# Attention scores from stacked high and low parts of q, and the mix of V for two graphs in one block

### What does this kernel compute?

```python
x = _layernorm(x + L0(x, adj))     # adj @ x @ weight + bias
x = _layernorm(x + L1(x, adj))     # attention from node scores, elu
x = _layernorm(x + L2(x, adj))     # below
x = _layernorm(x + L3(x, adj))     # three gated steps

def L2(x, w_qkv, w_proj, b_proj, gamma, beta, mask):
    b, n, d = x.shape
    qkv = (x @ w_qkv).reshape(b, n, 3, H, hd).transpose(2, 0, 3, 1, 4)
    q, k, v = qkv[0], qkv[1], qkv[2]
    attn = jnp.einsum('bhnd,bhmd->bhnm', q, k) * scale
    attn = jnp.where(mask[None, None] == 0, -jnp.inf, attn)
    attn = jax.nn.softmax(attn, axis=-1)
    o = jnp.einsum('bhnm,bhmd->bhnd', attn, v).transpose(0, 2, 1, 3).reshape(b, n, d)
    o = o @ w_proj + b_proj
    return o + layernorm(o) * gamma + beta
```

### Which lines change?

The scores of four heads come from two matmul pairs of 256 columns, each for two heads. One stack holds the high part of q for heads 0 and 1 in partitions 0 to 63 and its low part in partitions 64 to 127; the other holds them for heads 2 and 3 the other way round. The block diagonal of K holds each head's K twice, 64 partitions apart, so it takes twice the DMAs. The mix of V writes two graphs into one bank, and its high and low parts are taken for two graphs at once. One-element memsets that stood behind some of VectorE's waits are gone. The orders of all engines but SyncE are new; of those, TensorE's is shown whole.

```diff
@@ -38,42 +38,42 @@
 
 
 TENSOR_ORDER = """
-    g_u5.5+0 m_x3t+1 c_y.1+3 g_a.0+1 g_a.1+1 m_x2t.0+2 m_x2t.1+2 g_turn.4+0 g_turn.5+0 c_out0.0+3 m_k.0+2
-    m_k.1+2 g_hu.0+1 c_out0.1+3 m_v.0+2 m_v.1+2 g_hu.1+1 m_q.0+2 m_q.1+2 g_r.0+1 c_x1t.0+3 g_r.1+1 c_x1t.1+3
-    m_score.0+2 m_score.1+2 g_v.0+1 g_z.0+1 m_score.2+2 m_score.3+2 g_v.1+1 c_h.0+3 c_h.1+3 g_u5.0+1
-    m_turn.0+2 m_turn.1+2 g_u5.1+1 m_mix.0+2 g_z.1+1 g_turn.0+1 c_h.2+3 m_score.4+2 c_h.3+3 m_score.5+2
-    g_a.2+1 m_turn.2+2 g_turn.1+1 c_s2+3 g_hu.2+1 g_a.3+1 m_turn.3+2 g_hu.3+1 m_mix.1+2 g_r.2+1 g_r.3+1
-    m_score.6+2 m_score.7+2 g_z.2+1 m_turn.4+2 g_v.2+1 m_turn.5+2 g_v.3+1 c_et+3 g_u5.2+1 m_mix.2+2 c_hp.0+3
-    g_u5.3+1 g_z.3+1 m_turn.6+2 m_turn.7+2 g_turn.2+1 c_hp.1+3 m_mix.3+2 g_turn.3+1 g_a.4+1 g_a.5+1
-    m_proj.0+2 m_proj.1+2 g_hu.4+1 g_hu.5+1 c_y.0+4 g_r.4+1 g_r.5+1 g_v.5+1 g_v.4+1 g_z.4+1 g_z.5+1 g_u5.4+1
+    g_u5.5+0 g_z.5+0 m_x3t+1 g_a.0+1 c_out0.0+3 m_x2t.0+2 m_x2t.1+2 g_a.1+1 g_turn.4+0 g_turn.5+0 c_out0.1+3
+    m_k.0+2 m_k.1+2 g_hu.0+1 m_v.0+2 m_v.1+2 m_q.0+2 m_q.1+2 g_hu.1+1 g_r.0+1 c_x1t.0+3 g_r.1+1 c_x1t.1+3
+    m_score.0+2 m_score.1+2 g_v.0+1 m_score.2+2 g_v.1+1 m_score.3+2 g_z.0+1 c_h.0+3 g_u5.0+1 g_u5.1+1
+    g_z.1+1 c_h.1+3 m_turn.0+2 m_turn.1+2 c_h.2+3 c_h.3+3 g_turn.0+1 m_turn.2+2 m_turn.3+2 c_s2+3 g_a.2+1
+    g_turn.1+1 m_mix.0+2 g_hu.2+1 g_a.3+1 m_score.4+2 g_hu.3+1 m_score.5+2 m_score.6+2 g_r.2+1 g_r.3+1
+    c_et+3 g_v.3+1 m_score.7+2 g_v.2+1 g_u5.2+1 g_z.2+1 m_turn.4+2 g_u5.3+1 m_turn.5+2 c_hp.0+3 g_z.3+1
+    m_turn.6+2 m_turn.7+2 g_turn.2+1 c_hp.1+3 m_mix.1+2 g_a.4+1 g_turn.3+1 c_y.0+4 m_proj.0+2 g_a.5+1
+    m_proj.1+2 g_hu.4+1 g_r.4+1 g_hu.5+1 g_r.5+1 g_v.4+1 g_v.5+1 g_z.4+1 c_y.1+4 g_u5.4+1
 """
 SCALAR_ORDER = """
...
 VECTOR_ORDER = """
-    g_rh.0+1 c_x1lo.0+3 m_max.0+2 m_max.1+2 g_rh.1+1 c_x1lo.1+3 g_rlo.0+1 g_rlo.1+1 m_prd.0+2 m_max.2+2
-    m_prd.1+2 m_max.3+2 m_prd.2+2 g_update.0+1 m_olo.0+2 g_update.1+1 m_max.4+2 g_hlo.0+1 g_hlo.1+1
-    m_prd.3+2 m_max.5+2 c_scores+3 g_alo.2+1 g_alo.3+1 m_olo.1+2 m_prd.4+2 g_rh.2+1 m_prd.5+2 m_max.6+2
...
+    c_x1lo.0+3 g_rh.0+1 m_max.0+2 g_rh.1+1 m_max.1+2 c_x1lo.1+3 m_prd.0+2 g_rlo.0+1 m_max.2+2 g_rlo.1+1
+    m_prd.1+2 m_max.3+2 m_prd.2+2 g_update.0+1 m_prd.3+2 g_update.1+1 g_hlo.0+1 g_hlo.1+1 c_scores+3
+    m_olo.0+2 g_alo.2+1 m_max.4+2 g_alo.3+1 c_erd+3 m_max.5+2 m_max.6+2 m_prd.4+2 g_rh.2+1 g_rh.3+1
+    g_rlo.2+1 g_rlo.3+1 m_max.7+2 m_prd.5+2 m_prd.6+2 g_update.2+1 m_prd.7+2 c_eluin.0+3 g_update.3+1
...
 SYNC_ORDER = "m_spread.0+2 c_load+4 g_store+0 m_spread.1+2"
 AHEAD = 4
@@ -111,7 +111,6 @@
         minus_one = sb("minus_one", [128, G])
         one = sb("one", [128, G])
         eps = sb("eps", [128, G])
-        unused = sb("unused", [128, 5])
         wa = sb("wa", [128, KB, 2])
 
 
@@ -131,8 +130,13 @@
         fhi, flo = pair("f", [128, KB, G, N])
         k_both = sb("k_both", [128, 2, KB, G, N], F32R)
         khi, klo = k_both[:, 0, :, :, :], k_both[:, 1, :, :, :]
+
         kd_both = sb("kd_both", [128, 2, KB, HB, 2, N], F32R)
         kd_hi, kd_lo = kd_both[:, 0, :, :, :, :], kd_both[:, 1, :, :, :, :]
+
+
+        q_stack = (fhi, flo)
+        HIGH, LOW = slice(0, 64), slice(64, 128)
         vs = sb("vs", [128, G, D])
         P = [sb(f"p{i}", [128, H, N]) for i in range(2)]
         PT = [sb(f"pt{i}", [128, H, N]) for i in range(2)]
@@ -173,6 +177,10 @@
 
         def by_feat(tile):
             return tile[:, :, :].rearrange("p g (k f) -> p k g f", k=KB)
+
+        def mixed(ps):
+
+            return ps[:, 0, :].rearrange("p (b k n) -> p k b n", b=2, k=KB)
 
         def heads(ps):
             return ps[:, :, :].rearrange("p a (h n) -> p (a h) n", h=HB)
@@ -344,7 +352,8 @@
                 dst = kd_both[:, :, :, :, :, :].rearrange("p s k h g n -> p (s k) h g n").bitcast(F32)
                 for h in range(HB):
                     r = slice(h * HD, h * HD + HD)
-                    sp.dma_start(dst[r, :, h, :, :], src[r, :, own, :]).then_inc(k_spread, 16)
+                    for first in (h * HD, (h * HD + 64) % 128):
+                        sp.dma_start(dst[first:first + HD, :, h, :, :], src[r, :, own, :]).then_inc(k_spread, 16)
 
             def store(g):
                 sp.wait_ge(g_done, g + 1)
@@ -517,12 +526,13 @@
             def v_copy(g, i):
                 act.wait_ge(v_mm, 2 * g + i + 1)
                 if later(g):
-                    act.wait_ge(o_mm, G * g)
+                    act.wait_ge(o_mm, 2 * g)
                 act.activation(vs[:, 2 * i:2 * i + 2, :], node(MP)[:, 2 * i:2 * i + 2, :], ACT.Copy).then_inc(v_copied, 1)
 
             def q_hi_part(g, k_):
                 act.wait_ge(q_mm, KB * g + KB)
-                act.activation(fhi[:, k_, :, :], feat(MP)[:, k_, :, :], ACT.Copy).then_inc(q_hi, 1)
+                for stack, own in zip(q_stack, (HIGH, LOW)):
+                    act.activation(stack[own, k_, :, :], feat(MP)[own, k_, :, :], ACT.Copy).then_inc(q_hi, 1)
 
             def p_exp(g, n):
                 b, k_ = divmod(n, KB)
@@ -537,15 +547,14 @@
                 b, k_ = divmod(n, KB)
                 act.wait_ge(pt_mm, scores(g, n) + 1)
                 if b >= 2 or later(g):
-                    act.wait_ge(o_mm, G * g + b - 1)
+                    act.wait_ge(o_mm, 2 * g + b // 2)
                 act.activation(PT[b % 2][:, block_heads(k_), :], heads(MP)[:, block_heads(k_), :], ACT.Copy).then_inc(pt_copied, 1)
 
-            def o_hi_part(g, b):
-                act.wait_ge(o_mm, G * g + b + 1)
-                if b == 0:
-                    act.wait_ge(k_spread, 16 * HB * (2 * g + 2))
-                act.activation(khi[:, :, b, :], MP[:, 0, 0:KB * N].rearrange("p (k n) -> p k n", k=KB),
-                               ACT.Copy).then_inc(o_hi, 1)
+            def o_hi_part(g, i):
+                act.wait_ge(o_mm, 2 * g + i + 1)
+                if i == 0:
+                    act.wait_ge(k_spread, 32 * HB * (2 * g + 2))
+                act.activation(khi[:, :, two(i), :], mixed(MP), ACT.Copy).then_inc(o_hi, 1)
 
             def o_norm(g, i):
                 if later(g):
@@ -682,18 +691,12 @@
 
             rest(0, WEIGHTS[0:1])
 
-            def wait_apart(signal, value, spot):
-
-
-                dve.wait_ge(signal, value)
-                dve.memset(unused[:, spot:spot + 1], 0.0)
-
-            def stats(own, src, tiles, bn, n, done, spot):
+            def stats(own, src, tiles, bn, n, done):
 
                 st, mv = tiles[0], tiles[1]
                 for b in own:
                     dve.bn_stats(st[:, b, :], src[:, b, :]).then_inc(bn, 1)
-                wait_apart(bn, len(own) * (n + 1), spot)
+                dve.wait_ge(bn, len(own) * (n + 1))
                 for b in own:
                     last = dve.bn_aggr(mv[:, b, :], st[:, b, :])
                 last.then_inc(done, 1)
@@ -703,14 +706,14 @@
                 dve.wait_ge(x1p if n < 2 else x2p, 2 * g + i + 1)
                 if n >= 2 or later(g):
                     dve.wait_ge(c_rstd, 4 * g + n - 1)
-                stats((2 * i, 2 * i + 1), src, c_ln, c_bn, 4 * g + n, c_stats, 0)
+                stats((2 * i, 2 * i + 1), src, c_ln, c_bn, 4 * g + n, c_stats)
 
             def m_stats_part(g, n):
                 i, src = n % 2, (ob if n < 2 else on)
                 dve.wait_ge(o_biased if n < 2 else x3p, 2 * g + i + 1)
                 if n >= 2 or later(g):
                     dve.wait_ge(m_rstd, 4 * g + n - 1)
-                stats((2 * i, 2 * i + 1), src, m_ln, m_bn, 4 * g + n, m_stats, 3)
+                stats((2 * i, 2 * i + 1), src, m_ln, m_bn, 4 * g + n, m_stats)
 
             def y_lo_part(g, k_):
                 dve.wait_ge(y_hi, KB * g + k_ + 1)
@@ -734,7 +737,7 @@
                 dve.tensor_tensor(e_s, ps, s12[:, :, 0:1].to_broadcast((128, G, N)), ALU.add).then_inc(e_sum, 1)
                 dve.wait_ge(e_sum, g + 1)
                 dve.scalar_tensor_tensor(out=e_s, in0=e_s, scalar=SLOPE, in1=e_s, op0=ALU.mult, op1=ALU.max).then_inc(e_leaky, 1)
-                wait_apart(e_leaky, g + 1, 1)
+                dve.wait_ge(e_leaky, g + 1)
                 for b in range(G):
                     last = dve.tensor_tensor_reduce(e_s[:, b, :], e_s[:, b, :], adj_s[:, :], 1.0, LOWEST, ALU.mult,
                                                     ALU.max, emax[:, b:b + 1])
@@ -774,14 +777,16 @@
                 dve.tensor_tensor(klo[:, k_, :, :], feat(MP)[:, k_, :, :], khi[:, k_, :, :], ALU.subtract).then_inc(k_lo, 1)
 
             def q_lo_part(g, k_):
-                dve.wait_ge(q_hi, KB * g + k_ + 1)
-                dve.tensor_tensor(flo[:, k_, :, :], feat(MP)[:, k_, :, :], fhi[:, k_, :, :], ALU.subtract).then_inc(q_lo, 1)
+                dve.wait_ge(q_hi, 2 * (KB * g + k_ + 1))
+                for stack, own, other in zip(q_stack, (HIGH, LOW), (LOW, HIGH)):
+                    dve.tensor_tensor(stack[other, k_, :, :], feat(MP)[own, k_, :, :], stack[own, k_, :, :],
```

(91 more changed lines are left out.)

### What did one profiled run look like?

One profiled execution on the slowest core, in us unless ns is written; L12 is line 12 of the kernel. 1 busy time (PEld: TensorE's weight loads), 2 busy tenths in 40 slices (PEclk: granted clock), 3 DMA queues, 4 the chain that ended last, 5 costly groups with the idle time before them and its releaser, 6 DMA issues.

```text
span 1487.9 us, 26738 instructions
## 1 busy us (share of the span) xinstructions
PE 1408.5 (95%) x8768; PEld 1183.8 (80%) x8768; DVE 1103.0 (74%) x3633; ACT 984.1 (66%) x2620; POOL 552.6 (37%) x843
## 2 busy tenths in 40 slices
PE   4658999999999999999999999999999999999985
PEld 4547888888888888888888888888888888877864
DVE  4665787877778787777878777787877778786654
ACT  3464848667684866768486676848667684866643
POOL 2353253433425343342524334252434425342400
PEclk8798999999999999999999999999999999999998
DMA  5101011020101102010110201011020100101000
GB/s 152 29 15 33 11 29 30 1 58 1 48 11 29 30 1 58 1 49 10 29 29 1 58 1 49 10 30 30 1 57 2 49 10 15 30 1 43 1 15 15
DMA packets 41291, 39.86 MB, mean 27 GB/s; under 512 B 3777, under 2 KB 41153, under 8 KB 41153
## 3 DMA queue, kind: packets, MB, share of 16 engines
q1 hardware_dynamic: 41152, 38.16, 10.1%
HBM read 12.98 MB, written 8.39 MB: 14 GB/s over the span
## 4 chain that ended last, share of the span: by engine, by line
PE 68%; POOL 11%; DVE 10%; issue 6%; ACT 3%; DMA 0%; SPq 0%; POOLq 0%; ACTq 0%; DVEq 0%
PE GQ L254 7%; PE GQ L256 6%; PE GQ L255 6%; PE MP L254 5%; PE MP L256 5%; PE MP L255 5%; PE GP L254 4%; PE GP L255 4%; PE GP L256 4%; PE GP L932 4%; PE MP L1031 3%; PE CP L254 2%; PE MP L926 2%; POOL on L439 2%; PE CP L256 2%
## 5 line engine op out<-in xcount | busy, mean ns | idle before, releaser
L427 POOL TENSOR_TENSOR p<-p,prd 128x512 f32<-128x512 f32 x128 | 133.3, 1041 | 419.5 <-DVE prd L797 419.5
L532 ACT ACTIVATE p<-p,pnm 128x128 f32<-128x128 f32 x512 | 198.4, 391 | 27.5 <-DVE pnm L791 27.4
L254 PE MATMUL GQ<-a_lo,w_hi 128*128 128x512 f32 x384 | 157.4, 410 | 0.0
L256 PE MATMUL GQ<-a_hi,w_hi 128*128 128x512 f32 x384 | 151.9, 395 | 0.0
L255 PE MATMUL GQ<-a_hi,w_lo 128*128 128x512 f32 x384 | 151.5, 395 | 0.0
L848 DVE SCALAR_TENSOR_TENSOR rt<-rt,ht 128x512 f32<-128x512 f32 x96 | 64.6, 687 | 76.5 <-ACT rt L577 76.5
L787 DVE CUSTOM_DVE_ANT_0 p<-MP,mask 128x128 f32<-128x128 f32 x512 | 118.0, 285 | 1.1 <-issue 1.1
L434 POOL TENSOR_TENSOR x2b<-ob,x2b 128x512 f32<-128x512 f32 x32 | 41.4, 1293 | 168.9 <-DVE ob L809 168.9
L577 ACT ACTIVATE rt<-GQ,bias_r 128x512 f32<-128x512 f32 x96 | 65.3, 682 | 53.1 <-PE GQ L256 53.1
L594 ACT ACTIVATE hv<-GP,bias_v 128x512 f32<-128x512 f32 x96 | 66.0, 688 | 50.9 <-PE GP L256 50.8
L861 DVE TENSOR_TENSOR hv<-hv,ht 128x512 f32<-128x512 f32 x96 | 74.7, 779 | 32.0 <-ACT hv L594 32.0
(11 more groups left out here) (196 smaller groups left out, 4656.1 us busy)
## 6 DMA issues: line engine op xcount, KB each, us to landing
kd_both<-k_both SPq DMA_DIRECT2D x128, 128.0 KB, 2.6
xin<-in_x SPq DMA_DIRECT2D x16, 512.0 KB, 4.1
out<-hv SPq DMA_DIRECT2D x16, 512.0 KB, 2.9
p<-in_w SPq DMA_DIRECT2D x2, 256.0 KB, 4.6
p<-in_wqkv SPq DMA_DIRECT2D x2, 256.0 KB, 6.2
pt<-in_w SPq DMA_DIRECT2D x2, 256.0 KB, 3.5
hu<-in_w SPq DMA_DIRECT2D x2, 256.0 KB, 4.1
rt<-in_w SPq DMA_DIRECT2D x2, 256.0 KB, 4.7
```

What stands on the lines that cost most here:

```text
L254: pe.matmul(dst, lhs[0], rhs[1], start=start, stop=False, skip_group_check=shared)
L256: return pe.matmul(dst, lhs[0], rhs[0], start=False, stop=stop, skip_group_check=shared)
L427: pool.tensor_tensor(p, p, prd[b % 2][:, block_heads(k_)].unsqueeze(2).to_broadcast((128, HB, N)), ALU.mult).then_inc(sc_norm, 1)
L532: last = act.activation(p[:, h_, :], p[:, h_, :], ACT.Exp, bias=pnm[b % 2][:, h_:h_ + 1], scale=SCALE, accum_out=pden[b % 2][:, h_:h_ + 1])
```

### How long did it take before?

| | before |
|---|---|
| measured time, median of 3 runs (lowest to highest) | 1489.55 us (1489.09 to 1490.25) |
| the profiled execution's own time | 1489.78 us |
| its span | 1487.9 us |
| TensorE matmul, busy | 1408.5 us (95%), 8768 instructions |
| TensorE weight load, busy | 1183.8 us (80%) |
| VectorE, busy | 1103.0 us (74%), 3633 instructions |
| ScalarE, busy | 984.1 us (66%), 2620 instructions |
| GpSimd, busy | 552.6 us (37%), 843 instructions |
| hardware DMA queue | 38.16 MB, 10.1% of 16 engines |

### What did the forecast say?

TensorE's matmul starts were taken to bound steady state: 1489.5 - 29 (scores) - 1.4 (fp32 stretch) + 3 (fill) + 2 (stalls) = 1464 us, range 1453 to 1480.

### Faster or slower?

Faster: a run takes 1.0% less time than it did.

| | before | after |
|---|---|---|
| measured time, median | 1489.90 us | 1474.72 us (1473.70 to 1475.71) |
| ratio to before, 95% interval | | 0.9898 (0.9881 to 0.9915) |
| the profiled execution's span | 1487.9 us | 1472.1 us |
| step from one group to the next in mid-span | 86.78 us | 86.04 us |

The times of before are those of all its runs beside the changed kernel. The step is worked out from the starts of the last sum of layer 3 (line 879 before, 883 after) in VectorE's timeline.

The account below looks back on a forecast made before the run.

Parts of the forecast that it names:

- A block of scores from three matmuls at 0.233 us to four at 0.118 us: Score matmuls on TensorE: 0.70 us a block becomes 0.47, 0.23 us less for each of 128 blocks, 29 us in all.
- Added work lies beside the path: Splitting q on VectorE and ScalarE and doubled K spread bytes fit in spare time; VectorE gains 22 us, loses 17.
- The 2 us allowed for stalls: Program-order waits, such as the third graph's score waiting about 1.4 us for the mix's parts, add 2 us.
- TensorE sets the time, so what counts is how often it can start: Steady state: TensorE busy 183.63 of 184 us, so matmul start distances count, not modelled lengths.
- One stretch less of fp32 work, 1.4 us: One 128-column fp32 stretch less per group; the 512-column matmul behind it takes 0.32 us, not 0.23: 16 x 0.09 saved.
- The fill, of which 3 us of the saving were taken off: The fill at the start isn't bound by TensorE, so it keeps some 3 us of the saving.
- The rival, 1510 us from a 3 us stall behind the layer 1 scores: VectorE's low part queues behind layer 1 work; TensorE stands 3 us in each of 16 groups; slower had chance 0.07.

### Why the prediction held in direction and range, and where its sum was off

The forecast was 1464 us, in a range of 1453 to 1480; measured were 1474.72 us against 1489.90, so 15 us gained where 25.5 were forecast. The main cause of the outcome: the stacked scores save TensorE 1.75 us of issue time in each group, 28 us in all, and the half-height operations by which q is split for them take more than half of it back. With q split in whole-height operations and nothing else changed, the kernel took 1458.65 us (ratio 0.9798 instead of 0.9898), so the half-height split alone costs 1.0%, 15 us: TensorE waits 0.90 us for the low part of q in each group. With the scores as before in the changed kernel it took 1485.54 us, so the stacks bring 26 us with the whole-height split and 11 us with the half-height one. Two more waits, for the low part of r (0.99 us) and for the new h (0.64 us), come with the rest of the change and stand against one of 0.35 us before. That rest gains only 0.25%; that these waits are the reason is a reading, as no run took the one for r away.

That the time fell into the range was luck in part. A loss of 15 us and one of 7 us that the sum didn't have were met by gains that it didn't have either: a faster pace of the 512-column matmuls, which follows the place of the tiles (0.28 us of the 0.74 us that a step became shorter), and some 6.7 us in the last three steps, where the pipeline drains, which the kernel with the old scores had too.

- **A block of scores from three matmuls at 0.233 us to four at 0.118 us: right.** It takes 0.46 us in the timeline after, and the starts of all eight blocks of a group 3.97 us instead of 5.72.
- **"Added work lies beside the path", for the split of q: this step failed.** That half-height operations take as long as whole ones was right (0.69 us on VectorE, 0.59 us on ScalarE). But q sits between its product and the first score, in a layer whose steps share one PSUM tile, and four operations in place of two on each engine made TensorE wait 0.90 us in each group. Busy shares of 66% and 74% said nothing about that. In the old orders the same split cost 16 us too (1507.9 us with it, 1492.18 us without). The Trainium skill, VectorE: DVE Perf Modes, section "Why `tensor_reduce` can't reduce along partition axis", says that VectorE streams along the free dimension and that each partition is a lane of its own; the 64x512 and 128x512 rows at 0.69 us agree.
- **The 2 us allowed for stalls: wrong in place and size.** They were looked for at the third graph's score, behind the mix. There the profile shows no wait, and the start came at most 0.2 us late. (Eight fp32 matmuls stand in between there, not four, so 2.5 us of other work and not 1.9.) The waits stood at the first score, at the second half of layer 3's last product, the one with r, which needs the low part of r (0.99 us a group), and at the last transposes of layer 3, which need the new h (0.64 us). The waits for r and h were there with the old scores too, so an account of the stacks alone couldn't have found them; the new orders had to be followed engine by engine.
- **Not in the prediction: a collision of VectorE with GpSimd.** The new GpSimd order puts the add of x and bias (2.37 us, fp32 tiles in SBUF) beside VectorE's difference of two SBUF tiles, which then takes 2.86 us instead of 0.69 once a group, in 13 of 16 groups. With the add cut to one column the time fell to 1466.82 us (0.9850), and the wait for the new h was gone in mid-span. The Trainium skill, SBUF — State Buffer, section "Who interferes with whom", says that a VectorE instruction with two SBUF inputs contends with a GpSimd instruction that reads SBUF. The Trainium skill, SBUF — State Buffer, section "Summary: rules for kernel authors", adds that the one issued second is blocked until the first has finished. The trace agrees: the difference ends 0.55 us after the add does.
- **"TensorE sets the time, so what counts is how often it can start": true only as far as the order lets it.** With whole-height q and the stacks in the old orders TensorE had some 28 us less to issue, and the kernel took 1492.18 us against 1489.13. The saved time turned up as longer waits for x at the group's start, for the maxima and for h of layer 1, and as a fill 6.8 us longer. We read it so that a TensorE that is 99.8% busy, with 0.19 us of wait at one point, sits at the balance of two limits. Everything but the stacks gave 0.25% (1485.54 us with the old scores), yet beside it the stacks pay. Which part of it does that, the new orders, the mix for two graphs or the missing memsets (17 us on VectorE), wasn't taken apart; the moved tiles are not it, as the changed kernel with the old place of the tiles still took 1481.22 us (0.9923), where the stacks in the old orders took 1507.9 us.
- **One stretch less of fp32 work, 1.4 us: a wrong price.** The timeline of the kernel before shows it:

```profile
747.78 0.60 PE L926 MATMUL CP<-ident,x 128*128 128x128 f32 x4
748.13 0.48 PE L254 MATMUL MP<-kd_both,f_hi 128*128 128x512 f32 x1
748.45 0.39 PE L255 MATMUL MP<-kd_both,f_lo 128*128 128x512 f32 x1
```

  The five starts ahead of the last row take 748.45 - 747.78 = 0.67 us, which is 4 x 0.11 + 0.23: the 0.32 us behind the first 512-column matmul is made up for by an earlier start of it, so a stretch less gives next to nothing here. There are two less in a group, 13 instead of 15. The mix for two graphs does save TensorE something, 2.02 us instead of 2.30 in a group.
- **The fill, of which 3 us of the saving were taken off: more than that.** The last sum of the first group starts at 211.9 us in both kernels, so none of the saving had come through by then.
- **The rival, 1510 us from a 3 us stall behind the layer 1 scores, didn't come.** A time like it (1507.9 us) did appear, with the stacks in the old orders, for another reason.

The balance of a step, by distance between the starts of TensorE's matmuls (means over four steps in mid-span): the scores 1.75 us less, the mix 0.28 us less, all other matmuls 0.78 us less (0.6 us of it the faster pace of 204 matmuls of 512 columns), and the starts that had to wait 2.71 us instead of 0.58, so 2.13 us more. Together this is -0.68 us; measured -0.74.

What stays open is the wait for the low part of r, 0.6 to 0.9 us a group. It was there in every run with the new orders, with the old scores too, and no run took it away. Open too is what makes the fill longer with the stacks in the old orders.

### What carries over to other kernels?

When an engine is saturated and a change frees time on it, follow the first use of the changed operand back through the other engines and count their operations between its production and that use: two half-height operations took as long as two whole ones here, and on that chain they cost time whatever the busy shares are. Test a saving in the old order and in the new one, since an engine that works through a fixed order can give back as waits what it saves, as it did here in the old order. And before placing work on GpSimd, look what VectorE does in that stretch: a difference of two SBUF tiles beside it lost 2.17 us here to a GpSimd operation of 2.37 us.

### What did the runs show that was not expected?

The pace of fp32r matmuls depended on where tiles lie. By the declarations, and if each tile takes a multiple of 32 bytes (no trace holds an address), the tiles of layers 2 and 3 lie at 32 bytes past a multiple of 64 in a partition in the kernel before and at multiples of 64 in the changed one. In the kernels of the first kind 512-column matmuls started 0.2333 to 0.2337 us apart, in those of the second 0.2294 to 0.2305 us. All of it was at a granted clock of 1.00. Declaring a five-element tile that nothing uses in the changed kernel brought the slower pace back and 1481.22 us (ratio 0.9923 instead of 0.9898; the intervals overlap, but the step grew from 86.04 to 86.32 us). Declaring the tile behind all others in the kernel before brought the faster pace, 0.2302 us, and gained only 0.15% (1490.25 us against 1492.84). Only these two offsets were tried, and the reason wasn't looked for.
